# Attention loop: three peak banks in free rotation, and another order of half rounds on TensorE

**Profiler page.** How to read it: one execution, slowest core, us unless ns; L and a number is a source line. 1 busy time by engine, 2 the same in 40 slices (tenths; PEclk the granted TensorE clock), 3 DMA queues, 4 the chain that set the end, 5 groups by cost and what they waited for, 6 DMA issues and landing times.

```text
span 794.4 us, 17876 instructions
## 1 busy us (share of the span) xinstructions
PE 639.8 (81%) x4587; PEld 433.7 (55%) x4587; DVE 530.5 (67%) x1518; ACT 404.8 (51%) x880; POOL 421.7 (53%) x520
## 2 busy tenths in 40 slices
PE   4965888888872799999387799999887638999890
PEld 2312233325651499999143355555455426999890
DVE  6779999997455266555378989898645643665444
ACT  2655777772330256566075567676653213566550
POOL 5303999986477345545267534444444772544440
PEclk9985999999795899999679599999999959999996
DMA  7969999932011122221517421211002112222215
GB/s 204 320 224 254 247 248 249 248 89 80 2 37 47 50 80 74 72 72 44 170 49 256 147 62 45 63 42 42 4 0 87 41 50 58 80 75 67 67 41 165
DMA packets 88311, 84.43 MB, mean 106 GB/s; under 512 B 12896, under 2 KB 77400, under 8 KB 87976
## 3 DMA queue, kind: packets, MB, share of 16 engines
q1 hardware_dynamic: 82600, 71.89, 33.9%
q0 software_dynamic: 5632, 11.58, 4.4%
HBM read 37.98 MB, written 45.46 MB: 105 GB/s over the span
## 4 chain that ended last, share of the span: by engine, by line
PE 29%; issue 10%; DVE 5%; DMA 2%; SPq 2%; ACT 1%; POOL 1%; ACTq 0%; DVEq 0%; POOLq 0%
PE bank L642 6%; PE bank L633 6%; PE bank L2002 5%; PE bank L1933 3%; PE bank L1936 2%; DVE t_peak L1753 2%; PE bank L1978 2%; DVE X L246 1%; PE bank L626 1%; SPq L1413 1%; DMA work<-results 1%; PE bank L2029 1%; DVE t_tabs L1833 1%; PE bank L2112 0%; PE bank L2103 0%
## 5 line engine op out<-in xcount | busy, mean ns | idle before, releaser
L796 POOL TENSOR_TENSOR UN<-work 128x512 f32<-128x512 f32 x64 | 82.3, 1298 | 53.4 <-DVE work L1024 52.7
L1753 DVE TENSOR_REDUCE t_peak<-bank 128x1 f32<-128x512 f32 (+2 forms) x192 | 104.0, 592 | 8.8 <-PE bank L1936 6.6
L435 ACT ACTIVATE t_v_tiles<-bank,t_e_b1all 128x128 f32<-128x128 f32 x224 | 63.8, 368 | 53.2 <-PE bank L633 48.4
L435 ACT ACTIVATE m_dx_tiles<-bank,m_e_b1all 128x128 f32<-128x128 f32 x224 | 63.8, 368 | 51.7 <-PE bank L633 49.3
L407 POOL DMA_INDIRECT results<-t_A,t_e_to_row x56 | 53.5, 955 | 66.1 <-DVE t_A L549 37.6
L407 POOL DMA_INDIRECT results<-m_XC,m_e_to_row x56 | 53.7, 958 | 63.3 <-issue 33.2
L1171 PE MATMUL bank<-UN,ident 128*128 128x512 f32 x128 | 70.6, 633 | 14.7 <-POOL UN L796 14.3
L1024 DVE TENSOR_TENSOR_SCAN work<-bank,work 128x512 f32<-128x512 f32 x64 | 76.6, 1216 | 8.3 <-POOL UN L796 7.3
L539 DVE COPY UN<-w1all 128x512 f32 x112 | 47.9, 428 | 43.3 <-PE bank L633 29.8
L642 PE MATMUL bank<-w2all,t_v_tiles 128*128 x448 | 60.2, 277 | 3.2 <-ACT t_v_tiles L435 2.6
L642 PE MATMUL bank<-w2all,m_dx_tiles 128*128 x448 | 60.0, 277 | 1.1 <-issue 0.6
(11 more groups left out here) (328 smaller groups left out, 1428.8 us busy)
## 6 DMA issues: line engine op xcount, KB each, us to landing
xrows<-m_nothing SPq DMA_DIRECT2D x25, 1032.0 KB, 16.9
w1all<-in_e_w SPq DMA_DIRECT2D x6, 1024.0 KB, 12.4
work<-results SPq DMA_DIRECT2D x16, 256.0 KB, 4.4
m_dx_tiles<-xrows SPq DMA_DIRECT2D x56, 64.5 KB
t_v_tiles<-xrows SPq DMA_DIRECT2D x56, 64.5 KB
t_tabs<-stacks SPq DMA_DIRECT2D x32, 96.0 KB, 2.2
work<-stacks SPq DMA_DIRECT2D x32, 96.0 KB, 2.1
m_tabs<-in_e_b SPq DMA_DIRECT2D x1, 1536.0 KB
```

Of the source, the lines that this page charges most:

```text
L435: ins = act.activation(e.hid[:, mp, f * P:f * P + P], core.tiles(2 + mp)[:, f, :], ACT.Gelu, bias=row(e.b1all, x)[:, f:f + 1])
L796: g.tensor_tensor(hc[:, k % 4, :], h[:, k % 2, :], c_sb[:, k % 2, :], ALU.mult).then_inc(hc_ready, 1)
L1753: v.tensor_reduce(peak[p][:, a, ss[0]:ss[-1] + 1, qt], bank[:, f, 0:len(ss) * w].rearrange("p (j n) -> p j n", n=w), AX_X, ALU.max).then_i ...
```

**Timings so far.**

- median of 3 runs: 794.19 us (793.13 to 797.27)
- profiled execution: 796.17 us, span of the core 794.4 us
- TensorE busy over the span: 639.8 us (81%)
- VectorE busy: 530.5 us (67%)
- ScalarE busy: 404.8 us (51%)
- GpSimd busy: 421.7 us (53%)
- the maxima over peak banks (line 1753): 192 instructions, 104.0 us, 592 ns each

**Computes.**

```python
scores = jnp.einsum('bhqd,bhkd->bhqk', q, k) / math.sqrt(hd)
causal = jnp.triu(jnp.ones((S, S), dtype=bool), k=1)
scores = jnp.where(causal[None, None], -jnp.inf, scores)
attn = jax.nn.softmax(scores, axis=-1)
attn_out = jnp.einsum('bhqk,bhkd->bhqd', attn, v)
attn_out = jnp.transpose(attn_out, (0, 2, 1, 3)).reshape(B, S, D)
attn_out = attn_out @ Wo + bo
```

**Modification.** The twelve halves come in another order, and each position in the order has a bank of its own choice, so that one row group writes to different banks. TensorE's step takes the halves at other places between the score blocks: halves 0 and 1 ahead of the first score block, half 2 ahead of the last outputs of the unit before, the shift's transpose behind them and behind the read of half 0 (which now lies in bank 6), the fifth score block behind half 10. VectorE reads six halves ahead of the reciprocal of the normalisation, where it read five.

```diff
--- before.py
+++ after.py
@@ -1340,9 +1340,8 @@
     FIRST, LAST = 2, 4
 
 
-    HALVES = ((0, 0), (0, 1), (1, 0), (2, 0), (1, 1), (2, 1), (4, 0), (4, 1), (3, 0), (5, 1), (5, 0), (3, 1))
-    home = lambda n, a: 6 if n in (2, 3) else a
-    homes = [home(*x) for x in HALVES]
+    HALVES = ((0, 0), (0, 1), (2, 0), (1, 1), (1, 0), (2, 1), (3, 0), (4, 1), (4, 0), (3, 1), (5, 1), (5, 0))
+    homes = (6, 0, 1, 0, 1, 6, 0, 1, 6, 0, 1, 6)
     freed_by = lambda i: max(j for j in range(i - NP, i) if homes[j] == homes[i])
 
 
@@ -1838,7 +1837,7 @@
                 if more:
                     split_peaks(u + 1, 1 - p)
                 if more > 1:
-                    read_peaks(u + 2, p, range(5))
+                    read_peaks(u + 2, p, range(6))
                 if more == 1:
                     add_skip(0)
                     measure_xa(0)
@@ -1846,7 +1845,7 @@
                     add_skip(2)
                     measure_xa(2)
                     scale_xa(1)
-                between = (u + 2, p, range(5, 6)) if more > 1 else None
+                between = (u + 2, p, range(6, 7)) if more > 1 else None
                 if first:
                     read_peaks(*between)
                 else:
@@ -1858,7 +1857,7 @@
                 if more == 0:
                     scale_xa(2)
                 if more > 1:
-                    read_peaks(u + 2, p, range(6, NP))
+                    read_peaks(u + 2, p, range(7, NP))
 
             sweep(v, prepare, step)
             normalise(UNITS - 1)
@@ -2057,39 +2056,44 @@
                 if first:
                     pe.wait_ge(peak_read, LEAD + 2 * read_of(FIRST))
                 pe.wait_ge(shift_in[q], 32 * (i + 2))
-                scores(u, q, 0)
-                tail(0)
                 if first:
                     pe.wait_ge(peak_read, LEAD + 2 * NP)
                 if more > 1:
                     pe.wait_ge(unit_in[q2], 64 * (i2 + 1))
                 coming_peaks(0, 1)
+                scores(u, q, 0)
+                tail(0)
+                coming_peaks(2)
+                if not first:
+                    last_outputs(u - 1, 1 - p)
+                if more > 1:
+                    pe.wait_ge(peak_read, LEAD + NP * (u + 2) + 1)
                 if more:
                     turn_shift(u + 1, 1 - p)
-                if not first:
-                    last_outputs(u - 1, 1 - p)
                 tail(1)
                 scores(u, q, 1)
-                coming_peaks(2)
+                coming_peaks(3)
                 scores(u, q, 2)
                 tail(2)
+                coming_peaks(4)
                 if more:
                     pe.wait_ge(low_ready, LEAD + u + 2)
-                coming_peaks(3, 4)
+                coming_peaks(5)
                 if not first:
                     turn_output(u - 1)
-                coming_peaks(5, 6, 7)
+                coming_peaks(6, 7)
                 scores(u, q, 3)
-                scores(u, q, 4)
                 tail(3)
-                coming_peaks(8)
+                coming_peaks(8, 9)
                 pe.wait_ge(va_ready, LEAD + u + 1)
                 pe.wait_ge(cleared, LEAD + STEPS * u + 2)
                 if not first:
                     pe.wait_ge(a_ready, LEAD + u)
                 outputs(p, 0).then_inc(av_done[0], 1)
                 tail(4)
-                coming_peaks(9, 10, 11)
+                coming_peaks(10)
+                scores(u, q, 4)
+                coming_peaks(11)
                 pe.wait_ge(cleared, LEAD + STEPS * u + 4)
                 outputs(p, 1)
                 outputs(p, 3).then_inc(av_done[1], 1)
```

**Predicted.** The prediction took VectorE, taking turns with TensorE, as nearer to its bound. Idles removed, 0.31 us, less 0.15 us of new idle gave 0.16 us x 14 units = 2.2 us: 792.0 us, range 788.6 to 797.0.

**Effect.** Slower: a run takes 0.70% more time than it did.

The changed kernel takes 799.55 us (median of 15 runs, 795.57 to 803.72) beside 792.89 us of the kernel before in the same comparison (15 runs): ratio 1.0070, interval 1.0048 to 1.0091. It is slower, by about 5.6 us; 792.0 us with a range up to 797.0 was forecast. The profiled execution of the changed kernel itself took 795.57 us, with a span of 793.7 us beside 794.4 us before: it had reached the attention's first shift 7.3 us earlier, in code that the change does not touch, and lost that lead behind it. So the two traces are compared by stretches, not by their ends.

A forecast was written before the change was run, and what follows sets the result against it.

The forecast's parts named there:

- the forecast's sum: Attention loop: 0.31 us of idles removed against 0.15 us of new idle, 0.16 us x 14 = 2.2 us gained.
- The bound: Attention loop: the two engines take turns, VectorE nearer to its bound, busy about 7.16 of 7.85 us a unit.
- Half 0 ahead of the first scores: Start of the unit: filling halves 0 and 1 ahead of the first scores should remove the 0.16 us idle before half 0.
- Rotation and the reuse of banks: Rotation by three in the unit's second part should remove 0.15 us; reused banks and TensorE's order should add 0.15 us.
- The idle ahead of the late halves: Second part of the unit: VectorE's 0.15 us idle before its last halves should go, through rotation by three.
- The new idle ahead of half 3: Half 3 waits for the read of half 1; with half 0's bank reuse and TensorE's order, 0.15 us new idle.
- The way to be slower: Shift's transpose behind last outputs and half 0's read delays scores 1, halves 3 and 4, second exponential: 0.3 us/unit, 798.4 us.
- the 14 units that compute coming peaks: Attention loop: the units over which the gain was counted, at most 0.47 us each, 6.6 us or 0.8% in all.

**Why the prediction was wrong.**

The forecast was 792.0 us, a small gain; measured was 799.55 us beside 792.89, ratio 1.0070. The step that failed is the forecast's sum, which counted idles of VectorE and left out a moved piece of TensorE's work. The main cause is this one moved line: the fifth score block of a unit, which the change puts between halves 10 and 11, behind outputs 0 (the products of the first probability block with V), where it stood ahead of them. With that block put back alone, the ratio to the kernel before is 0.9998 (0.9954 to 1.0041) and the unit 7.77 us; with it moved alone in the kernel before, the ratio is 1.0087 (1.0051 to 1.0123) and the unit 8.18 us (7.84 in the kernel before, 7.99 in the changed one). Outputs 0 and outputs 1 are here the first and the second group of products with V in a unit, a half is one of the twelve bank fills that VectorE reads for the peaks of the unit after next, and a shift is the split negated peak, whose subtraction marks a unit.

- **The bound.** The forecast took VectorE, busy 7.16 of 7.85 us a unit, as nearest to its bound, and summed its idles. In the changed kernel the binding thing is a cycle through both engines: VectorE reads from half 0 up to the read that frees the bank of the last half ahead of outputs 0; then TensorE fills that half and runs outputs 0, the halves behind them, outputs 1 and half 0 of the next unit. An additional reduction over 128 columns directly ahead of the read of half 6, inside the cycle, lengthened the unit by 0.19 us; one of 0.28 us ahead of the read of half 0, outside it, by nothing. So in this kernel an idle of VectorE says what is left over, not what can be gained. Whether the same cycle already bound the kernel before was not tested.
- **The fifth score block.** The diff moves it and the forecast's sum has no term for it. Ahead of outputs 0 TensorE waits for VectorE's reads anyway, and the block runs there for nothing: from the read of half 0 to outputs 0 it is 4.65 us with the block there and without it. Behind outputs 0 it costs 0.23 us a unit (1.80 for 1.57 us from outputs 0 to outputs 1, block late and block back). Over the loop from the first shift to the last, that is 122.4 us for 120.3. In the kernel before, the block moved alone costs by two ways: 0.15 us between outputs 0 and outputs 1, and 0.18 us ahead of outputs 0, as GpSimd's clearing of the late block then holds VectorE's subtraction of the shift (0.51 us for 0.18).
- **Half 0 ahead of the first scores.** The idle of 0.16 us ahead of its read was forecast to go; it grew to 0.35 us, as VectorE had to wait for a TensorE that was later by the score block (with the block put back it is 0.17 us). The step was sound within its own stretch: from outputs 1 to the next read of half 0 it is 1.54 us for 1.76, 0.22 us gained.
- **Rotation and the reuse of banks.** The idle ahead of the late halves was forecast to go; by the ends and starts in the traces it shrank from 0.16 to 0.11 us (medians). The new idle ahead of half 3 was put at 0.15 us and is 0.13, but that ahead of half 2, 0.16 us, went for it, which the forecast had not counted. What it missed is that one more half, half 9, now stands ahead of outputs 0 and needs the read of half 6: from the read of half 0 to outputs 0 it is 4.65 us for 4.26. In sum, new banks and orders without the moved block gain 0.07 us a unit in the ten units compared (7.77 for 7.84), where 0.16 was forecast, and nothing over the loop as a whole (120.3 us from the first shift to the last, for 119.6, with TensorE's clock at its half level for 18.3 us of it, for 15.8).
- **The way to be slower.** The forecast named the shift's transpose behind the last outputs of the unit before, at 798.4 us. The time comes near the measured one, the mechanism does not: with the transpose there and only the score block put back, the unit is 7.77 us.
- **The last two units.** The forecast counted only the 14 units that compute coming peaks. In the last two of the 16, outputs 0 wait for the normalisation on VectorE, and the block behind them waits too: the last exponential of the loop starts 3.03 us behind the one before it, where it was 1.59 (3.03 with TensorE at its half clock; 1.95 in three other kernels that keep the block late and had the full one, 1.58 with the block put back). From the last shift to the feed-forward it is 24.6 us for 22.0; with the block put back in these two units alone, 22.9 us, and the ratio is 1.0021 (0.9980 to 1.0062) for 1.0070 (1.0048 to 1.0091); these intervals overlap, so the size rests on the stretches of the traces.

The sum by the two traces: 2.8 us from the first shift to the last, 2.5 us from there to the feed-forward, 1.3 us in the same code behind it; 6.6 us, beside 5.6 us by the ratio. Putting the block back takes 2.1 of the 2.8 and 1.7 of the 2.5 away. The other 0.7 and 0.8 us are not explained by any run. The last 1.3 us lie within the scatter of the same code: in the traces of all eight kernels compared here it took 208.4 to 211.9 us where TensorE's clock stood at its half level for 24 to 34 us of it (up to 760 us), and 212.8 to 216.5 us where it did for 41 us. The changed kernel had the half level from 660 to 667 us, the kernel before had not.

**What to carry to other kernels.**

Of a piece of work that is moved, ask what its engine was waiting for at the old place and whether it waits for anything at the new one: here the score block cost nothing in TensorE's wait for VectorE's reads, and 0.23 us in each unit behind the point that ends the wait. Find the cycle that sets the unit by measuring its stretches from marker to marker (here the read of half 0, outputs 0, outputs 1), rather than by adding an engine's idles or by its busy share: from 500 to 520 us TensorE was busy for all 20 us both at 7.77 us a unit, with the block put back, and at 7.99, with it late. And look at what a moved instruction does in the last rounds of a loop, where the work around it is gone: here the stretch from the last shift to the feed-forward lost 2.5 us, all the units ahead of it 2.8.

**What the hardware showed.**

A small VectorE operation can be held for the whole of a GpSimd instruction. The subtraction that forms the low part of the shift, 128x16 with two inputs in SBUF, takes 0.18 us alone. It took 0.51 us when it started 0.15 us behind the start of a GpSimd clearing of 0.64 us (the kernel before with the fifth score block moved alone), and 0.62 us when it started 0.04 us behind one (the changed kernel with an additional reduction ahead of the read of half 11), and it ended 0.02 us behind the clearing each time. VectorE's reductions from PSUM are not held by the same clearings: in the changed kernel those over 512 columns that ran beside a clearing for 0.3 us or more took 0.68 us (15 of them), those that ran beside none 0.68 us too (28). The Trainium skill, "SBUF — State Buffer", section "SBUF: two separate sides", says that VectorE and GpSimd share a port pair as an exclusive lock, and that a VectorE operation with two SBUF inputs is fully blocked while a GpSimd instruction that reads SBUF has it. The traces agree with it: in both cases the clearing had started first and the subtraction lasted until its end. The loss can appear or vanish with a shift of 0.1 us: in the changed kernel the subtraction starts 0.14 us ahead of the clearing in one unit and 0.01 us ahead in the next, and takes 0.18 us both times.
